# The order of steps in a two-layer kernel: middle projections ahead of key products, stores of x apart from the applies, attention reads spread, turns of the first and last groups moved

### Which function is being tuned?

```python
# layer 0
Q, K, V = X @ Wq + bq, X @ Wk + bk, X @ Wv + bv
S_ = jnp.tril(jnp.einsum('bqd,bkd->bqk', Q, K)) / dk
out = jnp.einsum('bqk,bql->bql', jax.nn.softmax(S_, axis=2), V)
x = x + _layernorm(_L0_attn_ref(_layernorm(x, axis=-1), ...), axis=-1)
# a feed-forward part that mixes each token with the one before
xr = mu_r * x + (1.0 - mu_r) * x_prev
xk = mu_k * x + (1.0 - mu_k) * x_prev
r = jax.nn.sigmoid(jnp.einsum('btc,dc->btd', xr, W_r))
k_act = jnp.square(jax.nn.relu(jnp.einsum('btc,dc->btd', xk, W_k)))
out = r * jnp.einsum('btc,dc->btd', k_act, W_v)
x = x + _layernorm(_L0_ffn_ref(_layernorm(x, axis=-1), ...), axis=-1)
# layer 1: attention of 16 heads of 64, without a norm ahead of it inside
raw_attn = jnp.einsum('bshe,bthe->bsth', Q, K * inv_sqrt_d)
A = jnp.einsum('bsth,bthe->bshe', jax.nn.softmax(raw_attn, axis=2), V)
P = jax.nn.gelu(A.reshape(n, s, 1024), approximate=False) @ Wpost
x = x + _layernorm(X + P, axis=-1)      # X is the normed x
# layer 1: feed-forward, hidden width 3072, integer weights
h = jax.nn.silu(gate) * up
x = x + _layernorm(jnp.einsum('bsh,dh->bsd', h, wd), axis=-1)
```

### Which lines change?

The steps themselves stay; their order and a few of their waits change. The store of x1 and x2 is issued as soon as x is ready, and the next load into that buffer now waits for the apply as well as for the store. The apply comes later after the statistics (5.6 instead of 4.2 on the plan's clock). The second read of shifted x1 (`hx_load(1)`) is placed during tile 30, where it stood behind tile 31, and the first mixes have other gaps. In `middle` the half of a projection group stands ahead of the four key products, where it stood behind them, and the next shifted read and mix follow the key products sooner. Stores of values, queries and keys become steps of their own, 3.4 behind their matmuls. The first three reads of keys, values and queries for attention stand 9 apart, where they stood together; x2 and weight reads are placed at three points where they stood at one. In the first feed-forward group and in the last (`G == 8`) the transposes and the `w_post` products stand at other places.

```diff
--- before.py
+++ after.py
@@ -535,7 +535,7 @@
         self.pair, self.pair_had, self.n_pair = {}, [None] * 3, 0
         self.ab, self.ab_had, self.n_ab = {}, [None] * 2, 0
         self.ot, self.ot_had, self.n_ot = {}, [None] * 3, 0
-        self.sum_due, self.n_att, self.late_t2 = None, 0, False
+        self.sum_due, self.n_att, self.late_t2, self.last_bank = None, 0, False, 0
         self.layer0()
         self.middle()
         self.last()
@@ -555,6 +555,7 @@
             return
         if n >= 4:
             self.until(*(("x1_out", n - 4) if n - 4 < 32 else ("x2_out", n - 36)))
+            self.until("turn", *(("b", n - 4) if n < 36 else ("c", n - 36)))
         if n >= 32:
             self.until("x1_out", tok(n - 32))
         self.xt_in.add(n)
@@ -590,7 +591,7 @@
         self.ab_had[bank] = who
 
     def turn_ab(self, *who):
-        self.take_ab(*who, bank=self.n_ab % 2)
+        self.take_ab(*who, bank=(self.n_ab + self.last_bank) % 2)
 
     def take_ot(self, *who):
         n = self.n_ot
@@ -625,7 +626,7 @@
             if kind != "a":
                 self.h_outs[T % 2] += 16
                 self.h_out[kind, T] = T % 2, self.h_outs[T % 2]
-                self.after(2.0, lambda: self.put("h_out", kind, T))
+                self.after(3.0, lambda: self.put("h_out", kind, T))
             self.tick(0.5)
 
         self.after(lag, apply)
@@ -639,11 +640,8 @@
 
     def prep1(self, T):
         self.put("b_stat", T)
-
-        def out():
-            self.put("x1_out", T)
-
-        self.turn("b", T, 4.2, out, 4.5)
+        self.put("x1_out", T)
+        self.turn("b", T, 5.6, lambda: None, 4.5)
 
     def hx_load(self, G):
         self.until("h_out", "b", tok(4 * G + 3))
@@ -747,8 +745,9 @@
             if T == 25:
                 self.after(9.0, lambda: self.mix("k", 0, 1.7))
             if T == 28:
-                self.mix("r", 0, 2.4)
-        self.after(1.0, lambda: self.hx_load(1))
+                self.mix("r", 0, 1.6)
+            if T == 30:
+                self.after(1.0, lambda: self.hx_load(1))
         for n in range(24):
             self.after(2.5 + 4.2 * n, lambda n=n: self.put("w1_in", n))
 
@@ -862,11 +861,11 @@
 
         def prep2():
             self.put("c_stat", T)
-            self.turn("c", T, 4.2, out, 5.0)
+            self.put("x2_out", T)
+            self.turn("c", T, 5.6, out, 5.0)
 
         def out():
-            self.put("x2_out", T)
-            self.after(12.0, lambda: self.load_xt(32 + T + 4))
+            self.after(10.0, lambda: self.load_xt(32 + T + 4))
 
         self.after(4.6, add)
 
@@ -880,6 +879,7 @@
         self.put("v1", T, 0)
         self.tick(8 * U)
         self.put("v1", T, 1)
+        self.after(3.4, lambda: self.put("v_out", T))
         self.tick(8 * U)
         self.spot()
 
@@ -891,6 +891,7 @@
         self.store_t2(self.take_t2("q1", *who), "qk", *who)
         self.take_t2("q2", *who)
         self.put("qk", *who, 1)
+        self.after(3.4, lambda: self.put("qk_out", *who))
         self.after(1.4, lambda: self.put("qk_sq", *who))
         self.after(5.0, lambda: self.put("qk_n", *who))
         self.tick(8 * U)
@@ -918,7 +919,7 @@
             self.qk(g, True, p)
         for p in range(4):
             self.qk(g, False, p)
-        self.after(2.5, lambda: self.h2_in(g + 1 if g < 3 else 5))
+        self.after(2.5 if g < 3 else 22.0, lambda: self.h2_in(g + 1 if g < 3 else 5))
 
     def middle(self):
         self.put("middle")
@@ -927,7 +928,7 @@
             for ti in range(4):
                 self.f_tile(4 * G + ti)
                 if G == 0 and ti == 0:
-                    self.after(2.0, lambda: self.mix("k", 1, 2.0))
+                    self.after(1.0, lambda: self.mix("k", 1, 1.9))
                 if 1 <= G <= 6:
                     self.put("cast", 4 * G - 4 + ti)
             if G == 0:
@@ -935,24 +936,27 @@
                 self.put("ones")
             if G == 7:
                 break
-            self.mix("r", G + 1, 2.3)
+            self.mix("r", G + 1, 2.3 if G else 1.5)
+            if G:
+                half, g = halves[G - 1]
+                half(g)
             for p in range(4):
                 self.keys(G + 1, p)
             if G < 6:
-                self.after(7.0, lambda G=G: self.hx_load(G + 2))
-                self.after(18.0, lambda G=G: self.mix("k", G + 2, 2.2))
+                self.after(0.5, lambda G=G: self.hx_load(G + 2))
+                self.after(9.0, lambda G=G: self.mix("k", G + 2, 2.2 if G else 3.5))
             if G == 0:
-                self.after(20.0, lambda: self.h2_in(0))
-            else:
-                half, g = halves[G - 1]
-                half(g)
+                self.after(18.0, lambda: self.h2_in(0))
         self.put("wp_load")
         self.after(20.0, lambda: self.h2_in(4))
         self.q_first(3)
         self.q_second(3)
         self.put("prefetch")
-        for J in range(NK):
-            self.put("kvq", J)
+        for p in range(4):
+            self.until("qk_out", 3, False, p)
+        self.put("kvq", 0)
+        for J in range(1, NK):
+            self.after(9.0 * J, lambda J=J: self.put("kvq", J))
         self.bound(0)
         self.beside()
 
@@ -970,6 +974,8 @@
             for h in range(2):
                 self.take_ab("nv", T, h)
                 self.put("nv", T, h)
+                if h:
+                    self.after(3.4, lambda T=T: self.put("v_out", T))
                 self.tick(8 * U)
                 self.sums()
                 yield 8 * U
@@ -986,6 +992,7 @@
                 self.take_t2("q2", *who)
                 self.take_ab("nqk", *who, 1)
                 self.put("nqk", *who, 1)
+                self.after(3.4, lambda who=who: self.put("qk_out", *who))
                 self.put("qk_sq", *who)
                 self.tick(8 * U)
                 self.sums()
@@ -1009,10 +1016,9 @@
                 if n == free:
                     self.until("x2_out", 31)
                     self.put("last")
-                    for T in range(3):
-                        self.load_x2(T)
-                    for k in range(NW):
-                        self.put("w_in", k)
+                if n in (30, 38, 46):
+                    self.load_x2((n - 30) // 8)
+                    self.put("w_in", (n - 30) // 8)
                 while self.n_att * (72 - free) < 64 * (n - free):
                     self.go(1)
 
@@ -1049,6 +1055,8 @@
         for n in range(0, 64 * NT + 2, 2):
             cur = [n, n + 1] if n < 64 * NT else []
             for m in cur:
+                if m % NT == 0:
+                    self.until("kvq", m // NT)
                 self.until("total", m // NT // 8 // NG)
                 self.put("score", m)
             for m in prev:
@@ -1153,6 +1161,21 @@
             return
         a = lambda ti: lambda: self.a_flip(w + ti)
         h = lambda ti: lambda: self.h3_flip(w + ti)
+        if G == 8:
+            yield from self.down(d, 0)
+            yield from self.down(d, 1, {0: a(0), 1: a(1)})
+            yield from self.w_post(w)
+            yield from self.down(d + 1, 0, {0: a(2), 1: a(3)})
+            yield from self.w_post(w + 1)
+            yield from self.down(d + 1, 1)
+            yield from self.w_post(w + 2)
+            yield from self.down(d + 2, 0, {0: h(0)})
+            yield from self.w_post(w + 3)
+            yield from self.down(d + 2, 1, {0: h(1)})
+            yield from self.down(d + 3, 0, {0: h(2)})
+            yield from self.down(d + 3, 1, {1: h(3)})
+            yield from self.gate_up(G - 1)
+            return
         for _ in self.down(d, 0):
             yield 0.0
         for _ in self.down(d, 1, {0: a(0), 1: a(1)}):
@@ -1172,11 +1195,12 @@
     def first_ffn(self):
 
         last = self.projections(7)
+        self.last_bank = 1
         for n in range(7):
             us = next(last)
+            yield us if n in (0, 4, 5, 6) else 0.0
             if n >= 3:
                 self.a_flip(n - 3)
-            yield us
         for T in range(4):
             for us in self.w_post(T):
                 yield us
@@ -1187,6 +1211,7 @@
         for n in range(5):
             yield next(last)
         self.h3_flip(3)
+        self.last_bank = 0
         yield from last
         self.sums()
         self.bound(1)
@@ -1196,7 +1221,8 @@
         for G in range(1, 10):
             n_att = min(64 * (G + 1), 8 * 64 + 1) - self.n_att
             ca = max(n_att, 1)
-            cf = (18 * LIGHT if G >= 2 else 18 * 8 * U) + (8 * LIGHT + 48 * 8 * U if G <= 8 else 0.0)
+            less = 3 * 8 * U if G == 1 else 0.0
+            cf = (18 * LIGHT if G >= 2 else 18 * 8 * U) + (8 * LIGHT + 48 * 8 * U if G <= 8 else 0.0) - less
             da, df = 0, 0.0
             for us in self.ffn(G):
                 df += us
@@ -2227,6 +2253,8 @@
             go(out=M.xa[n % 3][:], in_=tile(W["x"], tok(n))).then_inc(S_.xa_in[n % 3], 16)
         elif step == "xt":
             n, = k
+            if n >= 4:
```

(24 more changed lines are left out.)

### What does the profiler show before the change?

One profiled execution on the slowest core, in us unless ns is written; L12 is line 12 of the kernel. 1 busy time (PEld: TensorE's weight loads), 2 busy tenths in 40 slices (PEclk: granted clock), 3 DMA queues, 4 the chain that ended last, 5 costly groups with the idle time before them and its releaser, 6 DMA issues.

```text
span 3001.2 us, 61304 instructions; the slowest of 8 cores (2980.8 to 3001.2 us)
## 1 busy us (share of the span) xinstructions
PE 2865.7 (95%) x22022; PEld 1349.4 (45%) x22022; DVE 1436.4 (48%) x2440; ACT 1690.9 (56%) x1801; POOL 487.5 (16%) x1133
## 2 busy tenths in 40 slices
PE   7988999799999899989999999999999999999998
PEld 3444444344444344444444444444444444444443
DVE  4466677655655333353263263362362452542543
ACT  4555433343333367757648858758768668668210
POOL 3234424322222100010020020020020010110100
PEclk9999999899999999999999999999999999999999
DMA  9476747967665563335644434444444344443242
GB/s 197 113 187 173 174 127 163 209 145 185 162 153 134 143 184 112 95 109 157 180 155 144 155 127 165 142 147 142 135 154 159 122 167 142 136 153 126 92 141 85
DMA packets 238152, 441.79 MB, mean 147 GB/s; under 512 B 84640, under 2 KB 113312, under 8 KB 236320
## 3 DMA queue, kind: packets, MB, share of 16 engines
q1 hardware_dynamic: 225712, 398.02, 41.7%
q0 software_dynamic: 12144, 39.85, 9.4%
HBM read 367.54 MB, written 128.97 MB: 165 GB/s over the span
## 4 chain that ended last, share of the span: by engine, by line
PE 87%; DVE 4%; issue 3%; DMA 3%; ACT 2%; SPq 1%; POOL 1%; DVEq 0%; ACTq 0%; another core or an unknown queue 0%; POOLq 0%
PE ps L1227 12%; PE ps L1525 11%; PE ps L1532 11%; PE ps L1544 11%; PE ps L1473 9%; PE ps L1235 7%; PE p_t L1489 6%; PE ps L1220 4%; PE p_n L1489 4%; PE ps L1352 4%; PE ps L1265 2%; PE p_n L1220 2%; PE p_t L1251 1%; PE ps L1294 1%; DMA b_hx<-s_h 1%
## 5 line engine op out<-in xcount | busy, mean ns | idle before, releaser
L1690 ACT ACTIVATE c_pt<-ps,negm 128x1024 bf16<-128x1024 f32 x1024 | 1084.3, 1111 | 349.7 <-PE ps L1475 349.5
L2046 DVE SCALAR_TENSOR_TENSOR c_th<-c_th,ps 128x512 f32<-128x512 f32 x192 | 132.0, 688 | 492.0 <-ACT c_th L1708 491.4
L1525 PE MATMUL ps<-c_h,c_wg 128*128 128x512 bf16 x1536 | 364.7, 380 | 2.7 <-DMA c_wu<-s_wu 2.0
L1532 PE MATMUL ps<-c_h,c_wu 128*128 128x512 bf16 x1536 | 362.9, 379 | 0.0
L1544 PE MATMUL ps<-c_wd,c_hh 128*128 128x512 bf16 x1536 | 354.3, 381 | 5.2 <-DVE c_hh L2059 2.1
L1473 PE MATMUL ps<-c_q,c_k 64*128 64x512 bf16 x1024 | 310.4, 383 | 11.1 <-ACT c_pt L1690 11.1
L1475 PE MATMUL ps<-c_q,c_k 64*128 64x512 bf16 x1024 | 310.7, 383 | 0.0
L1489 PE MATMUL p_t<-c_v,c_pt 128*128 128x65 bf16 x4096 | 276.9, 195 | 0.6 <-DVE c_ar L1968 0.6
L1489 PEld LDWEIGHTS p_t<-c_v,c_pt 128*128 128x128 bf16 x4096 | 185.8, 97 | 200.4 <-issue 200.2
L1489 PE MATMUL p_n<-c_v,c_pt 128*128 128x65 bf16 x4096 | 270.7, 193 | 0.0
L1708 ACT ACTIVATE c_th<-ps 128x512 f32<-128x512 f32 x192 | 114.7, 597 | 228.5 <-PE ps L1525 227.9
(11 more groups left out here) (216 smaller groups left out, 3896.0 us busy)
## 6 DMA issues: line engine op xcount, KB each, us to landing
c_wg<-s_wg SPq DMA_DIRECT2D x192, 256.0 KB, 2.8
c_wu<-s_wu SPq DMA_DIRECT2D x192, 256.0 KB, 3.5
c_v<-s_v SPq DMA_DIRECT2D x64, 576.0 KB, 5.4
s_x<-r_xt SPq DMA_DIRECT2D x64, 512.0 KB, 7.3
c_k<-s_k SPq DMA_DIRECT2D x64, 512.0 KB, 4.2
r_xa<-x SPq DMA_DIRECT2D x32, 512.0 KB, 6.1
r_xt<-x SPq DMA_DIRECT2D x32, 512.0 KB, 4.5
r_xt<-s_x SPq DMA_DIRECT2D x32, 512.0 KB, 7.4
```

The costliest lines, as they stand in the source:

```text
L1525: ins = mm(M.ab[P.ab["gate", n][0]], M.wg[n % NW][:, dc * 128:(dc + 1) * 128], M.h3[:, dc * TG:(dc + 1) * TG], start=(dc == 0), stop=(dc = ...
L1532: ins = mm(M.ab[P.ab["up", n][0]], M.wu[n % NW][:, dc * 128:(dc + 1) * 128], M.h3[:, dc * TG:(dc + 1) * TG], start=(dc == 0), stop=(dc == ...
L1690: do(M.pt[n % 4][:], M.pair[n % 2], AF.Exp, bias=M.negm[:, at:at + 1]).then_inc(S_.exp, 1)
L2046: e.scalar_tensor_tensor(M.cth[n % 2][:], M.cth[n % 2][:], 1.0, M.ab[P.ab["gate", n][0]], op0=ALU.add, op1=ALU.mult).then_inc(S_.gate_ev, 1)
```

### How fast was the old version?

| | |
|---|---|
| time, median of 3 runs | 2998.91 us |
| the profiled execution, its time | 3002.5 us |
| span of its slowest core | 3001.2 us (all cores: 2980.8 to 3001.2 us) |
| mean granted TensorE clock, by core | 0.985 to 0.988 |
| TensorE matmuls busy | 2865.7 us, 95% of the span |
| ScalarE busy | 1690.9 us, 56% |
| VectorE busy | 1436.4 us, 48% |
| GpSimd busy | 487.5 us, 16% |
| chain that ended last | PE 87%, DVE 4%, issue 3%, DMA 3%, ACT 2% |

### What happened to the run time?

Slower: a run takes 0.61% more time than it did.

| | before | after |
|---|---|---|
| time, median of 6 runs of each | 3001.98 us | 3023.84 us |
| ratio, with its 95% interval | | 1.0061 [1.0034, 1.0089] |
| the profiled execution, its time | 3002.5 us | 3023.4 us |
| spans of its cores | 2980.8 to 3001.2 us | 2995.5 to 3022.1 us |
| granted clock by core | 0.985 to 0.988 | 0.984 to 0.986 (cores 0 to 3), 0.977 or 0.978 (4 to 7) |

The change made the kernel 0.6% slower; a gain of 25 us was forecast. The ratio compares undisturbed runs alone, which is why it is smaller than the ratio of the medians.

What follows compares the result with a forecast made beforehand. TensorE, busy 95% of the span, was taken as the bound, so only gaps at stage seams and clock lost beside them could be won: 15 + 7 + 3 = 25 us, from 2998.9 to 2974 us, range 2952 to 3001 us.

Steps and rivals of the forecast that it cites:

- between these places the middle is full, so projections ahead of key products bring nothing: Middle, between the seams: TensorE has no gaps there, so putting projections ahead of key products was given no gain.
- strongest counter case: First seam and six groups: later applies and sooner mixes collide on VectorE, key products wait 4 us each time; about 3010 us.
- The first seam, from layer 0 to the middle: Layer 0 to middle: shifted x1 read a tile earlier wins the 11.5 us wait, part of clock and transpose wait; 15 us.
- The seam to attention: Before attention: three reads compete with the projections' stores; spreading them wins about half of TensorE's idle 10.7 and 5.1; 7 us.
- The first and last groups: First and last feed-forward groups, 6.9 and 6.4 us idle: moved transposes let work stand behind them; 3 us in all.

### Why was the prediction wrong?

**The main cause.** The kernel was forecast at 2974 us and got 0.6% slower. Its middle (the feed-forward part of layer 0 with the projections of layer 1) took 520.7 us for 491.1 between its first and last receptance product. The step that failed is "between these places the middle is full, so projections ahead of key products bring nothing". That order costs 21 to 28 us. Put alone into the kernel before, it made it 1.2% slower (3032.3 us, the middle 519.0 us for 491.1); taken back alone from the changed kernel, it gave 2990.8 us and a middle of 499.9 us. A stretch in which TensorE is always busy shows no gap to win, but says nothing of what keeps it so. Key products need only ScalarE behind them (relu and square), and in their 14 us VectorE can go on with the sums, statistics and mixes of the four tiles ahead. Projections need squares on VectorE at once, and evictions on ScalarE, which stand there behind applies that wait for the statistics. With projections first, TensorE stood 6.4 or 6.9 us in each of five groups, 32.9 us in all on core 1, and worked 2.7 to 5.7 us at 1.2 GHz behind each. When the key mix on VectorE was cut to 8 of 512 columns in groups 2 to 7, in the changed order, the middle fell from 520.7 to 485.0 us: VectorE's backlog carries these waits. What share of them is GpSimd's, which works out the factors of the applies, was not tried.

The prediction's strongest counter case was a collision on VectorE, with 4 us in each of six groups and about 3010 us; its own terms give 3013 (2974, and 15 for the first seam, and 24). It had the engine right. The pauses came in five groups and cost 8 to 9 us each. The place was off as well: the projections and transposes waited there, and not the key products.

**A term that was missing.** The later applies and the separate stores were given no price in the sum. They cost 7 us in layer 0 and 11 to 14 in the middle: with them alone put back the kernel took 2996.4 us. The lag of the applies alone explains 4.7 us of the 7 and, in the changed order, 5.5 of the 11. The rest was not taken apart.

**The first seam, from layer 0 to the middle, forecast at 15 us.** The prediction held that a shifted read of x1 in the chain makes the key mix late, and that this read now stands a tile earlier. The read in the chain at 552 us is the third of the shifted reads. The one that moved a tile earlier is the second, issued at 484.0 us for 493.2 before. The third was issued at 545.7 us for 550.5, by its own shorter wait behind the key products. The hole did shrink: TensorE was busy 44.84 of 50 us for 30.65, and the waits of 11.5 us for the key mix and of 7.8 us for an apply vanished. But about half of this came with the order, to which the prediction gave nothing. Between 540 and 610 us TensorE was idle 18.4 us before and 6.1 after (medians of cores 0 to 3). With the order alone in the kernel before, and no read moved, both waits vanished as well; the projections waited 6.9 to 15.1 us for their input there, and the idle time was 11.9 us. With the reads moved and the old order, applies and stores, it was 13.1 us, 8.9 to 9.3 of them for the key mix. The mix began earlier in that kernel (549.1 us for 565.0 on core 1), but VectorE had the sums and statistics of tiles between its pieces and finished it at 580.1 us for 588.6. In that kernel layer 0 and the middle together were 6 us shorter than before (973.3 for 979.7 us), and not 15.

**The seam to attention, forecast at 7 us.** From the last receptance product to the first score it took 68.3 us for 72.6. The 4 us can't be put down to the spread reads. With the new order alone, and the reads together as before, it took 68.9 us; with the spread reads and the old order, applies and stores it took 71.7. The stores do stand in the chain there, as the prediction said: before, VectorE's squares waited 11.7 us for a store of queries, and TensorE 8.3 us behind them (core 1, at 1022 us). What spreading the reads gives by itself was not tried. The two instructions of the kernel before:

```profile
1021.52 0.69 DVE L1919 TENSOR_TENSOR b_t<-b_t 128x1024 bf16<-128x1024 bf16 x1 [11.73 <-DMA s_q<-b_t]
...
1022.97 0.61 PE L1449 MATMUL p_n<-b_t,ones 128*32 128x512 bf16 x2 [8.30 <-DVE b_nq L1930]
```

**The first and last groups, forecast at 3 us.** They gave 18.2 us (first score to first gate, 318.6 to 300.4) and 9.7 us (last score to end, 211.7 to 202.0). The term was sized from two stretches of 50 us, and counted less than a quarter of the 13.3 us idle in them. The trace of before had more: a 5.6 us wait of a score for ScalarE at 1272 us, 3.5 us for a transposed tile at 2825 us, and three phases of 6.8 us at the lower clock, from 1271, 1339 and 2824 us. After, one of 3.4 us (at 1289 us) is left of them. With the order alone these two stages took 315.7 and 209.8 us, so the gain lies in the other edits; most likely in the moved transposes and `w_post` products, which no run took out alone.

**The sum.** On cores 0 to 3 of the two profiled executions: the stages differ by +5.1 + 29.6 - 4.3 - 18.2 + 0.6 - 9.7 = +3.1 us, and the median spans differ by 3.9 us (2995.4 to 2999.3), 0.1%. Over all runs the medians of these cores differ by 11 to 14 us (2989 and 2992 to 3003); in which stage the rest falls these two profiles don't show. Cores 4 to 7 were slower still in the profiled run, by the stretches at 0.81. Whether the new order calls for those is open: the kernel before had none in its one profile, but the profiled execution with order, applies and stores put back had them on two cores too, and took 2986.9 us where the median of that kernel was 2975.0. Without the two parts that cost time the rest of the change is worth 0.8%, 27 us between the profiled executions. Of these, 24 us lie in the first and last groups, forecast at 3, and 6 in layer 0 and the middle, forecast at 15; the seam to attention gave 1 and the stage of the scores lost 4. That 2975.0 us is near the forecast of 2974 is chance.

### What carries over to other kernels?

Before reordering in a stretch that is full, look at what each kind of product asks of the other engines in the next few microseconds, and at how far those are behind; a product that asks little of the late engine is what hides its backlog. The pause of the bounding engine is then to be priced with the clock behind it: here 6.4 to 6.9 us idle cost 8 to 9. Before a gap is credited to a transfer in its chain, it is worth finding out which of the transfers it is and whether the edit moves that one. In a bundle of changes, price every edit that shifts an apply or a store, even those meant as side effects, and test the parts both ways: alone in the old kernel and taken out of the new one.

### What did the runs show of the hardware?

The granted clock had a third value besides 0.5 and 1.00: 0.812, in stretches of up to 161 us in the changed kernel, on cores 4 and 5 at the same time and, at another time, on 6 and 7. With order, applies and stores put back it was on 6 and 7 again, in stretches of up to 128 us, and in the profiles of the other six kernels no core had it. The other cores of the same die did not have this value then. The Trainium skill ("TensorE: Matmul & The Clock Gate", section "Seeing it yourself") describes a peak-current limiter that takes a whole die to 13/16, which is 0.8125, once three of its cores run dense matmuls, and holds it while the load lasts. The value agrees. The extent does not: here it held pairs of cores, and on core 4 the clock was back at 1.00 from 1060 to 1065 us with TensorE busy all of the time, so the measurement decides. What set it off no run here shows.
